# Load order, on-chip row copies, split K stacks and a moved last norm in a two-layer attention kernel

### What does this kernel compute?

```python
# layer 0
mask = (j <= i) & (i - j < 64)
bias = slopes[:, None, None] * (j - i)
x = layernorm(x + mha(x, x, ..., mask, bias), g1, be1)          # self attention
x = layernorm(x + mha(x, ctx, ..., None, None), g2, be2)        # cross attention
x = layernorm(x + gelu(x @ w1 + b1) @ w2 + b2, g3, be3)
# layer 1
q, k, v = rmsnorm(x, g_q) @ Wq, rmsnorm(ctx, g_c) @ Wk, rmsnorm(ctx, g_c) @ Wv
x = rmsnorm(x + softmax(q k^T / sqrt(8)) v @ Wo, ...) * g_out    # with a key mask
```

### Which lines change?

- **First loads.** x of batch 0 alone, ident, the first three of nine weights, the bias columns, x of batch 1; then the slope and mask rows of stack 0 from SyncE, the rows of ones and the two masks for scores from ACT. Each has a semaphore, waited for by its first user. The other weights, columns, constants and the rest of x come in step -1 behind unit 0's stacks; the feed-forward weights in step 0.
- **Rows by copy.** Stacks 1 and 2 get their constant rows by four on-chip transfers each from stack 0 (16 partitions x 8 KB, and 3 x 4 KB, per group).
- **Order.** B goes from the third to the last place of step -1; the weights of stages 1 and 2 and the bias columns for B are prepared on DVE right before B. In step -1 `load_stacks` of unit 1 comes after the maxima rows of unit 0, which are thus issued before it.
- **K stacks** in four transfers: heads 0 to 3 of both groups, then heads 4 to 7; the first maxima wait for the first pair alone.
- **The last norm**: mean square and the products on DVE, the power on GpSimd, one store per half, from SyncE and from ACT.

```diff
-SECOND_STEP = "XC Q B K X X V M0 X X"
+SECOND_STEP = "XC Q K X X V M0 X X B"
...
+        def copy_rows(eng, i):
+
+            for g in range(2):
+                eng.dma_start(kst[i][rows_in(g, ROW_X, HALF), :, :], kst[0][rows_in(g, ROW_X, HALF), :, :]
                               ).then_inc(stack_rows[i], 16)
+                eng.dma_start(qst[i][rows_in(g, ROW_X, ROW_0), :, :], qst[0][rows_in(g, ROW_X, ROW_0), :, :]
+                              ).then_inc(stack_rows[i], 16)
...
+            sp.dma_start(xs[:, 0, :, :], a["x"][0].rearrange("(t p) d -> p t d", p=P)).then_inc(x_first, 16)
             sp.dma_start(ident[:, :], a["c_ident"]).then_inc(x_first, 16)
...
+            sp.dma_start(win[:, 0:3, :], a["w_in"][:, 0:3, :]).then_inc(win_loaded, 16)
...
+            sp.dma_start(xs[:, 1, :, :], a["x"][1].rearrange("(t p) d -> p t d", p=P)).then_inc(x_second, 16)
+            sp.wait_ge(stack_zeroed[0], 2)
+            load_rows(sp)
...
-                for g in range(2):
-                    sp.dma_start(k[rows_in(g, 0, ROW_X), :, col:col + nk],
-                                 kd_rows[:, LOCAL * g:LOCAL * g + LOCAL, 0:nk]).then_inc(stacks_loaded, 16)
+                for half, loaded in enumerate((stacks_loaded, stacks_rest)):
+                    for g in range(2):
+                        first = LOCAL // 2 * half
+                        sp.dma_start(k[rows_in(g, 0, ROW_X), first:first + LOCAL // 2, col:col + nk],
+                                     kd_rows[:, LOCAL * g + first:LOCAL * g + first + LOCAL // 2, 0:nk]
+                                     ).then_inc(loaded, 16)
...
                 if s.i == -1:
+                    sp.dma_start(win[:, 3:9, :], a["w_in"][:, 3:9, :]).then_inc(win_rest, 16)
+                    sp.dma_start(cols[:, :], a["columns"]).then_inc(cols_loaded, 16)
+                    sp.wait_ge(ones_loaded, 64)
+                    for i in range(1, STACKS):
+                        sp.wait_ge(stack_zeroed[i], 2)
+                        copy_rows(sp, i)
+                    for dst, src in const_loads():
+                        sp.dma_start(dst, src).then_inc(consts_loaded, 16)
                     sp.dma_start(xs[:, 2:B, :, :], a["x"][2:B].rearrange("b (t p) d -> p b t d", p=P)
                                  ).then_inc(x_loaded, 16)
-                    sp.wait_ge(stack_zeroed[2], 2)
-                    load_rows(sp, 2)
+                if s.i == 0:
+                    sp.dma_start(w1[:, :], a["L0_xattn_w1"]).then_inc(ffn_loaded, 16)
...
-                early = s.main is None or s.main.stage > 0
+                early = s.i == -2 or s.i >= B
...
+                if n == MAXT[u.stage] // 2:
+                    pe.wait_ge(stacks_rest, 32 * (u.index + 1))
...
+            act.dma_start(identb[:, :], a["c_identb"]).then_inc(masks_loaded, 16)
+            act.dma_start(band[:, :], a["c_mask_q"][:, 1, :]).then_inc(masks_loaded, 16)
             act.wait_ge(power_set, 1)
             nc.scalar.copy(spare[:, :], minushalf[:, :])
             act.wait_ge(stack_zeroed[0], 2)
-            load_rows(act, 0)
-            act.wait_ge(first_loaded, FIRST)
+            load_ones(act)
...
+            def other_weights():
+                dve.wait_ge(win_rest, 16)
+                weights_of(1)
+                dve.wait_ge(cols_loaded, 16)
+                weights_of(2)
...
+            def normalise_last(u):
+
+                chain = attn_norm
+                dve.wait_ge(chain.stats, QT * u.index + QT)
+                nc.vector.tensor_scalar(chain.ms[:, :], chain.ysum[:, :], 1.0 / D, RMS_EPS, ALU.mult, ALU.add
+                                        ).then_inc(last_root, 1)
+                dve.wait_ge(last_powered, 1)
+                dve.wait_ge(out_stored, 16 * u.batch)
+                alone(dve)
+                for t in range(QT):
+                    nc.vector.scalar_tensor_tensor(chain.zg[:, t, :], chain.y[:, t, :], chain.rs[:, t:t + 1], gam[3],
+                                                   ALU.mult, ALU.mult).then_inc(last_scaled, 1)
...
+                        if what == "B":
+                            other_weights()
...
-            finish_attention(unit(UNITS - 1))
+
+            pool.wait_ge(last_root, 1)
+            nc.gpsimd.tensor_tensor(attn_norm.rs[:, :], attn_norm.ms[:, :], minushalf[:, 0:QT], ALU.pow
+                                    ).then_inc(last_powered, 1)
```

More of the change, by code:

```diff
@@ L359, in const_loads @@
             yield wo[:, :, :], a["w_out"]
+            yield rows[:, :, :], a["vectors"].rearrange("(o v) d -> o v d", o=1).to_broadcast([P, 10, D])
             yield pick[:, :], a["c_pick"]
[L361 to L365, removed]
         CONSTS = 16 * len(list(const_loads()))
-        STACK_ROWS = 16 * 10
+        STACK_ROWS = (16 * 6, 16 * 4, 16 * 4)
@@ L377, in _ @@
-            sp.wait_ge(stack_zeroed[1], 2)
-            load_rows(sp, 1)
+            sp.dma_start(win[:, 0:3, :], a["w_in"][:, 0:3, :]).then_inc(win_loaded, 16)
+            for g in range(2):
+                sp.dma_start(qk_cols[rows_in(g, 0, HALF), :],
+                             a["columns"][:, 0:4].rearrange("(a b e) n -> a b e n", b=2, e=2 * DH)[:, g, :, :]
+                             ).then_inc(qk_cols_loaded, 16)
+            sp.dma_start(xs[:, 1, :, :], a["x"][1].rearrange("(t p) d -> p t d", p=P)).then_inc(x_second, 16)
@@ L786, in _, with weights_of @@
                         square_inputs(u, what)
+            act.wait_ge(last_scaled, QT)
+            act.dma_start(out[B - 1].rearrange("(t p) d -> p t d", p=P)[:, 1, :], attn_norm.zg[:, 1, :]
+                          ).then_inc(last_stored, 16)
         @block.vector
         def _(dve):
[L790 to L795, removed]
+            def weights_of(s):
                 for i, n in enumerate("qk"):
@@ L802, in _ @@
                     ins.then_inc(qk_weights, 1)
[L803 removed]
+            nc.vector.memset(minushalf[:, :], -0.5).then_inc(power_set, 1)
+            nc.vector.memset(zero[:, :], 0.0).then_inc(zero_set, 1)
+            nc.vector.memset(kst[2][:, :, :].bitcast(U32), 0).then_inc(stack_zeroed[2], 1)
+            nc.vector.memset(qst[2][:, :, :].bitcast(U32), 0).then_inc(stack_zeroed[2], 1)
+            dve.wait_ge(win_loaded, 16)
+            weights_of(0)
             for i in range(2):
                 nc.vector.memset(xc[i][:, 0:PAD], 0.0).then_inc(pads_set, 1)
[L806 to L809 removed]
             for i in range(2):
@@ L818, in _ @@
                 ins.then_inc(values_set, 1)
+            def other_weights():
[3 more added lines that the diff above has]
+                weights_of(2)
+                nc.vector.tensor_scalar(w["v2"], win[:, 8, :], cols[:, 5:6], None, ALU.mult).then_inc(v_weights, 1)
+                dve.wait_ge(zero_set, 1)
+                for s in range(2):
+                    nc.vector.tensor_scalar(bvb[:, s, :], zero[:, :], cols[:, 10 + s:11 + s], None, ALU.add
+                                            ).then_inc(bias_cols, 1)
             def make_key_mask():
```

78 lines of the change are left out of this document (46 added, 32 removed).

### Where does the old version spend its time?

The page is one execution under the profiler, slowest core; times in us unless marked ns, Lnnn a source line. Parts: engine busy times, 40 slices in busy tenths (PEclk is TensorE's granted clock), DMA queues, the critical chain, the costliest instruction groups (busy, mean ns, idle before and its releaser), DMA issues.

```text
span 596.5 us, 17406 instructions
## 1 busy us (share of the span) xinstructions
PE 535.9 (90%) x6868; PEld 293.6 (49%) x6868; DVE 440.7 (74%) x884; ACT 424.8 (71%) x658; POOL 340.3 (57%) x642
## 2 busy tenths in 40 slices
PE   3377989887899999999999999999999999998983
PEld 1255666663444444555554545454555444443431
DVE  6234656554989998888878788888787898989911
ACT  2135555553087887789889898989898888786782
POOL 5434578883372744646477767585858556362051
PEclk9669999996689999999999999999999999999998
DMA  6664445554515527242433435261707081643000
GB/s 175 165 162 111 112 111 150 149 159 85 134 61 123 150 31 178 92 90 96 84 116 66 129 52 144 38 157 24 174 10 178 11 184 43 137 127 47 11 12 18
DMA packets 85335, 61.08 MB, mean 102 GB/s; under 512 B 5682, under 2 KB 84834, under 8 KB 85218
## 3 DMA queue, kind: packets, MB, share of 16 engines
q1 hardware_dynamic: 85096, 59.87, 41.6%
q10 hardware_dynamic: 158, 0.10, 0.1%
HBM read 33.13 MB, written 26.22 MB: 100 GB/s over the span
## 4 chain that ended last, share of the span: by engine, by line
PE 71%; DVE 7%; DMA 6%; POOL 4%; issue 4%; ACT 2%; SPq 2%; ACTq 1%; POOLq 0%; DVEq 0%
PE pv L585 20%; PE dps L566 14%; PE aps L526 10%; PE dps L656 4%; DVE negmax L840 4%; DMA kst<-k_parts 3%; PE dps L673 3%; PE aps L638 3%; DMA qst<-mT 3%; PE aps L617 3%; DVE negmax L836 3%; PE aps L626 2%; PE dps L661 2%; PE dps L548 2%; PE aps L614 1%
## 5 line engine op out<-in xcount | busy, mean ns | idle before, releaser
L840 DVE TENSOR_REDUCE negmax<-dps 128x1 f32<-128x512 f32 x512 | 322.0, 683 | 45.0 <-PE dps L566 42.8
L708 ACT ACTIVATE probs<-aps 128x1024 f32<-128x1024 f32 x288 | 283.9, 1025 | 56.5 <-PE aps L526 31.7
L585 PE MATMUL pv<-probs,vp 128*32 128x256 f32 (+1 forms) x3072 | 160.1, 335 | 0.4 <-ACT probs L708 0.4
L566 PE MATMUL dps<-kst,qst 61*128 61x512 bf16 x512 | 123.4, 395 | 8.4 <-DMA kst<-k_parts 2.8
L526 PE MATMUL aps<-qst,kst 64*128 64x256 bf16 x1024 | 97.2, 273 | 2.3 <-ACT probs L708 1.1
L585 PEld LDWEIGHTS pv<-probs,vp 128*32 128x32 f32 x3072 | 70.9, 111 | 56.7 <-issue 27.8
L930 POOL TENSOR_SCALAR mcap<-negmax 128x16 f32<-128x16 f32 x48 | 12.1, 253 | 149.8 <-DVE negmax L840 61.7
L566 PEld LDWEIGHTS dps<-kst,qst 61*128 61x128 bf16 x512 | 32.5, 94 | 80.3 <-DVE negmax L840 62.1
L526 PEld LDWEIGHTS aps<-qst,kst 64*128 64x128 bf16 x1024 | 39.1, 94 | 48.8 <-ACT probs L708 18.7
L836 DVE TENSOR_REDUCE negmax<-dps 128x4 f32<-128x512 f32 x64 | 41.2, 686 | 23.0 <-PE dps L557 22.8
L956 POOL TENSOR_TENSOR qr<-qf,qs 128x256 f32<-128x256 f32 x24 | 16.1, 671 | 48.4 <-ACT qs L728 30.1
(11 more groups left out here) (126 smaller groups left out, 769.5 us busy)
## 6 DMA issues: line engine op xcount, KB each, us to landing
kst<-k_parts SPq DMA_DIRECT2D x32, 384.0 KB, 6.2
qst<-q_parts SPq DMA_DIRECT2D x48, 192.0 KB, 3.8
k_parts<-ks SPq DMA_DIRECT2D x16, 384.0 KB, 2.7
q_parts<-qs SPq DMA_DIRECT2D x24, 192.0 KB, 2.0
cin<-in_ctx_dram SPq DMA_DIRECT2D x16, 256.0 KB, 2.9
k_parts<-ks SPq DMA_DIRECT2D x16, 256.0 KB, 3.0
q_parts<-qs SPq DMA_DIRECT2D x24, 128.0 KB, 1.9
k_parts<-ks SPq DMA_DIRECT2D x24, 128.0 KB, 3.1
```

The lines of the kernel that those rows point to most:

```text
L566: mm = nc.tensor.matmul(dve_entry("X", u.index, n + g), q[rows_in(g, 0, ROW_M), four, tile * P:(tile + 1) * P], k[rows_in(g, 0, ROW_M), fo ...
L585: mm = nc.tensor.matmul(pv[32 * j:32 * j + 32, dst:dst + n], vp[u.parity][:, c, 4 * quad + j, :], probs[:, quad, src:src + n], start=(quad ...
L708: nc.scalar.activation(probs[:, quad, part * 1024:(part + 1) * 1024], src, ACT.Exp, scale=SCALE).then_inc(act_emptied, 1)
L840: ins = nc.vector.tensor_reduce(negmax[:, tile, at:at + 1], src, AX.X, ALU.max, negate=True)
```

### How fast was the old version?

| | |
|---|---|
| median of 3 runs | 595.97 us (595.77 to 596.03) |
| the profiled execution | 598.34 us, of which the span of the trace is 596.5 |
| PE busy | 535.9 us, 90% of the span |
| DVE busy | 440.7 us, 74% |
| ACT busy | 424.8 us, 71% |
| GpSimd busy | 340.3 us, 57% |
| moved by DMA | 61.08 MB, mean 102 GB/s |

### Faster or slower?

Faster: a run takes 1.0% less time than it did.

| | before | changed |
|---|---|---|
| median, 4 runs each | 596.0 us (595.8 to 597.2) | 590.14 us (589.0 to 591.4) |
| ratio, 95% interval | | 0.9897 (0.9875 to 0.9920) |
| profiled execution, span | 598.34, 596.5 us | 590.5, 588.6 us |
| PE busy | 535.9 us | 536.1 us |

The kernel is 5.9 us faster; 7.3 were forecast, 588.7 as the time. In the two profiled executions the difference is 7.8 us. All of it is idle time taken from TensorE, whose busy time is the same.

What follows compares the result with a forecast made beforehand. TensorE was taken to bound the cross and last attention, with loads, queues or the tail last elsewhere. Terms -2.7 - 0.9 - 2.3 - 1.4 = -7.3 us took profiled 598.34 to 591.0, as median 588.7; range 584.5 to 592.3.

Steps and rivals of the forecast that it cites:

- The start, 4.6 + 1.2: Up to unit 0's first maxima: ACT's copy 4.6 us earlier through fewer loads, split K stack 1.2 us more.
- What survives of it, -2.7: Start's gain left at unit 2's first scores, 38.16 to 35.5: -2.7 us of 5.8, bounds -4.2 to -0.5.
- the argument through TensorE's queue and DVE's bias columns: Start: B follows DVE's preparation after its last maximum; XC of unit 2 starts at 32.0, leaving 1.7 us of 5.8.
- (a), SyncE: Start: SyncE's queued loads, copies and stores hold 2.8 MB; K parts readable from 33.5, unit 1's first half at 37.0.
- The backlog rival: Start: copies and constants delay unit 1's K, or SyncE's issue stalls; total gain only -4.2, 591.8 us; chance 0.15.
- (c): Start: first scores move from 38.16 to 35.5, -2.7 us; unit 1's maxima from 39.98 to 37.3.
- Self waits, -0.9: Later self-attention units: K-stack waits of 0.9 us in two units go; bounds 0 and -0.9.
- The passage, -2.3: Passage to cross attention: first K half at 136.8 cuts TensorE's 2.78 us wait to 0.5; -1.2 if bandwidth is shared.
- The end, -1.4: Last norm: products on DVE bring the last store's issue from 594.31 to 592.9; bounds -0.8, -1.8.
- The last step to the time: Whole kernel: profiled 598.34 becomes 591.0; the runs' median being 2.4 us lower is carried over, giving 588.7.
- clock kept: Start and passage: shorter TensorE gaps spare part of the clock falls, -3 us more, 585.7; chance 0.20.
- B blocks: Start: TensorE's queue stands in B until output weights and row vectors land; 597 us or more; chance 0.04.

Runs made afterwards that it cites:

- second profile: Kernel before and changed kernel profiled again with no edit: spans 596.2 and 586.8 us; runs 598.4 and 590.0 us, changed ratio 0.986.
- x late: Changed kernel with only batch 2 of x loaded in step -1, batches 3 to 7 in step 0, feed-forward weights in step 3: 586.7 us, ratio 0.982.
- the last norm alone: Kernel before with only the last norm on VectorE, power on GpSimd, and its store in two: 596.2 us, ratio 0.996.
- The split alone: Kernel before with only the K stacks in four transfers: 592.7 us against 597.8, ratio 0.992.
- weights early: Changed kernel with VectorE's preparation of later weights and bias columns ahead of M0 of unit 0 instead of right before B: 590.8 us, ratio 0.987.
- both: Changed kernel with VectorE's weight preparation ahead of M0 and batches 3 to 7 of x loaded in step 0: 586.0 us, ratio 0.981.
- K stacks in two: Changed kernel with K stacks in two transfers again, one for each group: 593.95 us, ratio to before 0.994.
- the changed kernel with idle products: Changed kernel plus twenty unread 128x128 identity products on TensorE ahead of the first maxima: 587.5 us, ratio 0.984.

### Why was the prediction right, and where it was not?

**The start, 4.6 + 1.2.** Right: copy at 5.18 (5.3 forecast), first maxima at 18.55 (18.5).

**What survives of it, -2.7.** The place of this term was right, its size not: 1.9 us in the first pair of profiles, 0.3 in the second. B at 30.65 (30.6 forecast), XC at 31.68 (32.0), first scores at 35.11 (35.5): the argument through TensorE's queue and DVE's bias columns held to half a microsecond. K of unit 1 was there at 38.15, not 37.0, and so became the limit. The step that failed is (a), SyncE: I gave the eight copies 3.4 us of issue, 0.43 each, the price of a weight load. In the trace they are issued from 17.52 to 23.1, 5.6 us, at 0.55 to 0.92 each. The prediction itself had a better price, 6.5 us for the ten row transfers that ACT issued, which gives 5.2 for eight. The six stores took 5.0 us instead of 3, in a queue that held 2.8 MB by the prediction's sum. The K parts landed at 34.28, 33.5 forecast, and the first half of K 3.9 us on, where I took 3.5. x, too, was issued later (24.6, not 22.7) and landed after 6.9 us, at 31.5, just in time for XC; in the second profile it was 0.68 us late. "x late" shows the bytes as a cause of the slow stores; the copies' own issue time was read, not varied alone. The backlog rival thus came true in part, in the first pair at 0.8 us and not at 2.2.

The base of the term was weak as well: (c) counts from first scores at 38.16, behind a wait of 1.01 us. In the second profile of before, and in that of the last norm alone, whose start is the same, that wait is absent (37.40 and 37.41). One trace of the kernel before could not show this.

**Self waits, -0.9.** All went. From unit 2's maxima to the passage the profiles give 1.0 and 1.5. The wait ahead of unit 2's maxima went too, but about 0.4 us was given back, because TensorE's tiles stayed slow until 41 us though the work came 1.8 us sooner.

**The passage, -2.3.** The mechanism was right and the size low: the whole wait of 2.8 us went, and 0.1 more (3.4 us in the second pair, whose wait in before was 3.25). I let the first half land where the first transfer of before had landed. But SyncE issued the K loads 3.3 us earlier there (131.6 to 128.3), TensorE came only 2.8 us earlier, and halves of 192 KB landed after 3.4 us and more. The split alone leaves 1.5 us of wait at this place, so the other edits helped it. Undoing the split costs 3.9 us, adding it alone gives 5.0. The passage and the self waits came to 3.2 in the sum, 4.4 with the first stack. But the first stack's 1.2 did not survive in either experiment, and what fills its place is the stretch behind the passage (see the rivals).

**The rule** of the Trainium skill ("DMA: Bandwidth & Descriptors", Rules for kernel authors) against two transfers to disjoint partition halves, followed here, would have cost 3.9 us. It speaks of when both have landed; the split here is by heads, in the order of use, and the consumer waits for the first half alone.

**The end, -1.4.** 1.5 in the trace, 1.8 by the runs. DVE's pass over one tile took 0.30 us.

**The sum** of the steps, -7.3, stands against 7.8 in the first profiles, 5.9 in the first runs and 8.0 in a larger group. The time, 588.7, was 1.4 us low, well within the range. That the sum came so near is partly luck: the start gave 0.8 to 2.4 us less than forecast, the passage and the stretch behind it 1.1 to 3.7 more. The last step to the time, one profiled execution carried over to a median of three runs, was the weak one: three runs of before within 0.3 us looked like a sure base, and 24 runs of it spread over 6.6 us.

**Rivals.** The clock at the passage fell all the same: a granted clock of 0.81 from 133 to 139 us, 0.62 from 139 to 145. But it came back sooner. Granted clock is the third number from the right here (windows of the kernel before, then of the changed one):

```profile
160.00:170.00 10.00, 10.00 (x71) 5.04 (x72) 8.61 (x18) 4.50 (x8) 2.21 (x7) 0.63 0.35 53
```
```profile
160.00:170.00 10.00, 10.00 (x110) 4.60 (x102) 8.72 (x17) 8.44 (x12) 7.44 (x11) 0.97 0.07 19
```

From cross attention's first maxima to the last square the kernels with the long wait at the passage took 450.6 to 451.7 us in four traces (before twice, the last norm alone, K stacks in two). Without it, seven of nine traces took 449.1 to 449.6; the other two, the changed kernel's first profile among them, 451.1 and 451.5. With the split alone it was 449.5, behind a wait of 1.5. So "clock kept" came true in part, at some 2 us of the 3 in most executions and at 0.5 in the first pair. That the shorter wait is the cause is read from these traces; no run varied it apart from the split. "B blocks" did not occur in the changed kernel, where B waited for DVE, but does as soon as DVE's part is moved away (weights early, both) or the constants are issued two microseconds later.

### What carries over to other kernels?

A transfer that several consumers use in order may be split in the order of its use even where the halves run one after the other: look for the row in which the first consumer waits for the whole, and read the landing of the first transfer. Loads that nobody needs yet cost what stands behind them in the queue, so before moving one, add up the bytes ahead of the next transfer on the path and price the issues by the same kind of transfer. Where two limits lie within a microsecond, an edit that removes one can show nothing; try both together before dropping either. And take two traces of the kernel before: a wait that is in one and not in the other is no base for a term.

### What did the runs show of the hardware?

TensorE's first instructions run at the slow rate in all fourteen traces, whatever the granted clock in the record says. In the kernel before, two 128x128 transposes took 0.69 us at 3.92 us, with a granted clock of 1.00 shown, and the same pair 0.38 us at 62.33:

```profile
3.92 0.69 PE L604 MATMUL aps<-ident,xs 128*128 128x128 f32 x2 [3.92 <-DMA ident<-in_c_ident_dram]
...
62.33 0.38 PE L604 MATMUL aps<-ident,xs 128*128 128x128 f32 x2
```

So the record starts at 1.00 and agrees with the instructions only from its first change on. In ten of the traces it stays at 1.00 through the first 120 us, while the tiles go from slow to fast. The prediction's sentence that the clock fell after 7.59 us of idle read the record's change from 1.00 to 0.50 as a fall; the second profile of the same kernel has the same idle and the same slow tiles and no such change. The tile of 0.64 us is the slow rate (1.2 GHz), that of 0.41 the fast one. When the fast rate comes to stay goes with the waits just ahead of it. In the six traces in which TensorE waited 0.56 to 1.47 us for K or for maxima rows at 37 to 39 us, it came at 41 us or later (before's first profile, the split alone, the changed kernel twice, weights early, and the changed kernel with idle products). In the other eight, where it had been busy nearly without a break, it came at 33 to 39 us: at 38.2 in before's second profile, at 38.0 with K stacks in two, at 38.8 in x late, near 36 with both edits. This is read from the traces; no run varied such a wait alone.

On-chip copies between stacks cost SyncE more to issue than the weight loads: 0.55 to 0.64 us for 16 rows of 8 KB and 0.66 to 0.92 for 3 rows of 4 KB, against 0.43 us for a load of 192 or 384 KB of weights. The small loads into the same rows (slopes, padding mask) cost 0.7 to 0.8 us each and the bias columns (6 KB) 0.43, so the number of bytes doesn't set the price.
